# Moving scatters, norm steps and a softmax between engines in a fused attention, expert and graph kernel

## The diff under test

The twelve tiles of the last chunk, which were scattered behind the preparation of load 7, are scattered between the preparations of loads 2 to 7, with nine, six, seven, six, four and four tiles ahead of them. The norm steps of the last stage's first group stand behind four of the second group's eight gathers, and not behind all eight. In the attention's softmax the subtraction of the maximum becomes the bias of two exponentials on ScalarE, which add up the sum as well, and the multiplication by the reciprocal becomes two ScalarE instructions; VectorE keeps the maximum, its negative and the reciprocal.

```diff
-        TILES_BEFORE_LOAD = (6, 5, 5, 4, 4, 0)
+        TILES_BEFORE_LOAD = (9, 6, 7, 6, 4, 4)
...
             for q, tiles in zip(range(2, E0), TILES_BEFORE_LOAD):
                 for unit in range(unit, unit + tiles):
+                    if unit == CHUNK_T0[3]:
+                        pool.wait_ge(routed, 4)
                     scatter(unit // GT, unit % GT)
                 unit += 1 if tiles else 0
                 prepare(q, q, q % 2)
-            assert unit == CHUNK_T0[3]
-            pool.wait_ge(routed, 4)
+            assert unit > CHUNK_T0[3]
             for unit in range(unit, TILES):
                 scatter(unit // GT, unit % GT)
...
-            for par in range(2):
-                gather_y(At4(0, par))
+            gather_y(At4(0, 0))
+            gather_slots(At4(0, 1))
+            gather_rows(At4(0, 1), range(0, 2))
             norm2(At4(0, 0))
+            gather_rows(At4(0, 1), range(2, GT))
...
             def exp_w(g):
                 act.wait_ge(w_sub_done, g + 1)
-                act.activation(w_exp[:, :, :], w_sub[:, :, :], ACT.Exp).then_inc(w_exp_done, 1)
+                wait(act, w_rcp_done, g)
+                for b in range(2):
+                    act.activation(w_exp[:, b], bank[7][0:GT, b * NODES:(b + 1) * NODES], ACT.Exp, bias=w_neg[:, b:b + 1],
+                                   accum_out=w_sum[:, b:b + 1]).then_inc(w_exp_done, 1)
+
+            def prob(g):
+                act.wait_ge(w_rcp_done, g + 1)
+                wait(act, p_mm, g)
+                for b in range(2):
+                    act.activation(w_prob[:, b], w_exp[:, b], ACT.Copy, scale=w_rcp[:, b:b + 1]).then_inc(w_prob_done, 1)
...
                 copy_zv(GT * g + 2)
+                if g >= 1:
+                    prob(g - 1)
...
-                dve.tensor_tensor(w_sub[:, :, :], rows, w_max[:, :].unsqueeze(2).to_broadcast([GT, 2, NODES]),
-                                  ALU.subtract).then_inc(w_sub_done, 1)
-
-            def prob(g):
-                dve.wait_ge(w_exp_done, g + 1)
-                dve.tensor_reduce(w_sum[:, :], w_exp[:, :, :], AX.X, ALU.add).then_inc(w_sum_done, 1)
-                dve.wait_ge(w_sum_done, g + 1)
+                dve.tensor_scalar(w_neg[:, :], w_max[:, :], -1.0, None, ALU.mult).then_inc(w_sub_done, 1)
+
+            def one_over_sum(g):
+                dve.wait_ge(w_exp_done, 2 * (g + 1))
                 dve.reciprocal(w_rcp[:, :], w_sum[:, :]).then_inc(w_rcp_done, 1)
-                dve.wait_ge(w_rcp_done, g + 1)
-                dve.tensor_tensor(w_prob[:, :, :], w_exp[:, :, :],
-                                  w_rcp[:, :].unsqueeze(2).to_broadcast([GT, 2, NODES]), ALU.mult
-                                  ).then_inc(w_prob_done, 1)
```

More of the change, by code:

```diff
@@ L235, in program @@
         w_max = sb("w_max", [GT, 2])
-        w_sub = sb("w_sub", [GT, 2, NODES])
+        w_neg = sb("w_neg", [GT, 2])
         w_exp = sb("w_exp", [GT, 2, NODES])
@@ L338, in program @@
         w_exp_done = sem("w_exp_done")
-        w_sum_done = sem("w_sum_done")
         w_rcp_done = sem("w_rcp_done")
@@ L744, in _, with gather_slots @@
                 prepare(q, q - E0, q % 2)
-            def gather_y(g):
+            def gather_slots(g):
                 wait(pool, x2_done, g.n - 1)
@@ L756, in gather_y, with gather_rows @@
                 pool.sem_inc(pool_held, 1)
-                for j in range(GT):
+            def gather_rows(g, tiles):
+                for j in tiles:
                     for c in range(2):
@@ L761, in gather_y @@
                                                 IndirectOffsetOnAxis(ap=at, axis=0)).then_inc(yg_in[g.slot], 16)
+            def gather_y(g):
+                gather_slots(g)
+                gather_rows(g, range(GT))
             def norm2(g):
@@ L906, in _ @@
             exp_w(GROUPS - 1)
+            prob(GROUPS - 1)
             route_exp_of(2, 2)
@@ L1059, in p_to_columns @@
             def p_to_columns(g):
-                pe.wait_ge(w_prob_done, g + 1)
+                pe.wait_ge(w_prob_done, 2 * (g + 1))
                 pe.matmul(bank[7][:, P:P + GT], w_prob[:, :, :].rearrange("j g n -> j (g n)"),
@@ L1069, in route_ranks @@
                 if part < FIRST:
-                    pe.wait_ge(w_sub_done, ROUTE_AT[part] + 2)
+                    pe.wait_ge(w_exp_done, 2 * (ROUTE_AT[part] + 2))
                     to = bank[7][:, RANKS:]
@@ L1641, in _ @@
                 if g >= 1:
-                    prob(g - 1)
+                    one_over_sum(g - 1)
                 if g + 2 < GROUPS:
@@ L1721, in _ @@
             stats_x1(GROUPS - 2)
-            prob(GROUPS - 1)
+            one_over_sum(GROUPS - 1)
             add_x1(GROUPS - 1)
```

## The program it belongs to

```python
# 1: attention by an adjacency matrix, one softmax over the 64 nodes of each graph
q, k = jnp.split(X @ Wqk, 2, axis=-1); v = X @ Wv
w = inv_scale * mask * einsum('bid,bid->bi', q, einsum('bij,bjd->bid', adj, k * mask))
x = x + softmax(w, axis=1)[:, :, None] * v
# 2: eight experts, two picked for each token (sparsemixer), hidden size 512
h = gelu(xt @ w1[e]) * (xt @ w3[e]); out += comb[:, e:e+1] * (h @ w2[e])
# 3: three graph layers  adj @ (x @ W) + b, relu between them
# 4: one of 16 matrices for each graph, picked by the mean row:  gate * (x @ We[idx] + be[idx])
```

## The kernel as it stood

| | before |
|---|---|
| median of 3 runs | 1357.08 us |
| profiled execution, its own time | 1357.81 us |
| its span in the trace | 1355.9 us |
| PE busy | 1222.5 us (90%) |
| DVE busy | 789.8 us (58%) |
| POOL busy | 586.5 us (43%) |
| ACT busy | 533.8 us (39%) |
| mean granted TensorE clock | 0.964 |
| granted clock, 500 to 520 us | 0.82 |
| DVE and ACT busy, 30 to 120 us | 73.7 and 61.4 us |
| first norm steps of the last stage begin on POOL | 941.04 us |

### One profiled run, no edit

One profiled execution on the slowest core, in us unless ns is written; L12 is line 12 of the kernel. 1 busy time (PEld: TensorE's weight loads), 2 busy tenths in 40 slices (PEclk: granted clock), 3 DMA queues, 4 the chain that ended last, 5 costly groups with the idle time before them and its releaser, 6 DMA issues.

```text
span 1355.9 us, 28617 instructions
## 1 busy us (share of the span) xinstructions
PE 1222.5 (90%) x7190; PEld 1031.5 (76%) x7191; DVE 789.8 (58%) x2154; ACT 533.8 (39%) x1148; POOL 586.5 (43%) x856
## 2 busy tenths in 40 slices
PE   7988885998899969999999999995999998999974
PEld 6766664887788858888888888884777776777762
DVE  2788867677444424444444444443677776878762
ACT  4766654442223313333333333331455454454530
POOL 4556785466565684303303311006445454454310
PEclk9999988999999979999999999997999999999996
DMA  9668664456666656334424431113367776687746
GB/s 299 189 192 263 209 206 158 144 172 187 179 194 206 193 155 217 101 100 147 122 84 141 147 98 58 51 54 105 86 174 195 216 222 186 198 216 204 197 131 164
DMA packets 172363, 222.37 MB, mean 164 GB/s; under 512 B 34177, under 2 KB 131201, under 8 KB 172289
## 3 DMA queue, kind: packets, MB, share of 16 engines
q1 hardware_dynamic: 133632, 129.29, 32.8%
q0 software_dynamic: 38656, 92.30, 22.3%
HBM read 159.00 MB, written 62.52 MB: 163 GB/s over the span
## 4 chain that ended last, share of the span: by engine, by line
PE 50%; DVE 6%; issue 3%; POOL 1%; DMA 1%; ACT 1%; SPq 1%; DVEq 0%; POOLq 0%
PE bank L1132 26%; PE bank L1223 9%; PE bank L1209 5%; PE bank L1261 4%; PE bank L1156 3%; DVE work L1784 2%; PE bank L1124 1%; PE bank L1235 1%; POOL work L760 1%; DVE st L1799 1%; DVE work L1791 1%; ACT xg L953 1%; DVE w_lo L1859 1%; DVE w_lo L1865 1%; SPq L571 0%
## 5 line engine op out<-in xcount | busy, mean ns | idle before, releaser
L889 ACT ACTIVATE hsT_hi<-bank 128x512 fp32r<-128x512 f32 x135 | 80.7, 598 | 371.0 <-PE bank L1156 371.0
L1700 DVE TENSOR_TENSOR work<-bank,work 128x512 f32<-128x512 f32 x135 | 93.3, 691 | 174.3 <-PE bank L1132 87.3
L1223 PE MATMUL bank<-gw_sb,work 128*128 128x256 f32 x768 | 184.9, 388 | 0.0
L1132 PE MATMUL bank<-w_hi,xsT_hi 128*128 x540 | 182.0, 418 | 0.0
L1132 PE MATMUL bank<-w_lo,xsT_hi 128*128 x540 | 170.7, 398 | 0.0
L1132 PE MATMUL bank<-w_hi,xsT_lo 128*128 x540 | 168.5, 393 | 0.0
L1223 PEld LDWEIGHTS bank<-gw_sb,work 128*128 128x128 f32 x768 | 140.5, 191 | 17.3 <-ACT work L948 0.2
L679 POOL TENSOR_TENSOR w_lo<-work,w_hi 128x256 fp32r<-128x256 f32 x192 | 134.8, 733 | 38.2 <-issue 38.2
L760 POOL DMA_INDIRECT work<-ys_dram,slot_now x128 | 125.9, 984 | 49.2 <-issue 36.0
L646 POOL DMA_INDIRECT xs_dram<-xg,slot_now x128 | 126.7, 990 | 38.4 <-issue 32.5
L670 POOL DMA_DIRECT2D w_hi<-in_w x48 | 35.6, 759 | 248.6 <-PE bank L1132 248.6
(11 more groups left out here) (187 smaller groups left out, 2275.1 us busy)
## 6 DMA issues: line engine op xcount, KB each, us to landing
work<-in_we SPq DMA_DIRECT2D x128, 256.0 KB, 2.9
work<-in_w POOLq DMA_DIRECT2D x48, 512.0 KB, 6.2
w_hi<-in_w POOLq DMA_DIRECT2D x48, 512.0 KB, 5.6
work<-xs_dram SPq DMA_DIRECT2D x135, 128.0 KB
ys_dram<-work SPq DMA_DIRECT2D x135, 128.0 KB
work<-in_x SPq DMA_DIRECT2D x16, 512.0 KB, 6.6
x_dram<-work SPq DMA_DIRECT2D x16, 512.0 KB, 3.0
n_dram<-work SPq DMA_DIRECT2D x16, 512.0 KB, 3.7
```

What stands on the lines that cost most here:

```text
L889: act.activation(hsT_hi[:, i.slot], bank[0][:, :], ACT.Copy).then_inc(hsT_hi_ready, 1)
L1132: mm = pe.matmul(to, a[:, k * P:(k + 1) * P], w[:, ds(w_columns + k * n, n)], start=(a is hi and w is w_hi and k == 0), stop=(a is lo and ...
L1223: mm = pe.matmul(bank[2 + pair][:, j * D:(j + 1) * D], hT[:, 2 * pair + j, k], gw_sb[:, layer, k], start=(k == 0), stop=(k == KD - 1))
L1700: dve.tensor_tensor(h_sb[:, i.slot], bank[4 + i.slot][:, :], g_sb[:, i.slot], ALU.mult).then_inc(h_done, 1)
```

## Forecast, written ahead of the run

The prediction costed TensorE's waits in three stages, with VectorE the fuller engine in attention: 1357.1 - 13.1 - 2 - 3.5 - 1 = 1337.5 us. It forecast 1338 us, between 1330 and 1346 us.

## Timing with the edit

The kernel now needs 1.7% less time.

The kernel after takes 1333.22 us (median of 4 runs, 1331.70 to 1334.28), beside 1356.25 us before (median of 4, 1353.16 to 1357.68): a ratio of 0.9832, 95% interval 0.9811 to 0.9854. That is 23.0 us, or 1.7%.

The account below looks back on a forecast made before the run.

Parts of the forecast that it names:

- The wait at the boundary goes altogether, 13.1 us: Expert stage, between its two parts: TensorE's whole wait for gathered rows goes once the last 24 scatters move forward, 13.1 us.
- 2 us more for the clock behind the wait: Expert stage, after the gap: TensorE ran below full clock (0.82 between 500 and 520 us), costing about 2 us more.
- 3.5 us from the norm steps: Start of the last stage: norm steps placed between the eight gathers start some 3.5 us sooner, saving 3.5 us.
- 1 us from the softmax: Attention stage: relief of the fuller VectorE counts a little, partly given back by two more hops between engines, 1 us gained.
- The feared way to slower, ScalarE held up for VectorE's reciprocal: Attention: waiting ScalarE delays later copies and norm tiles 1.4 us in each of 16 groups, 22 us, about 1359; slower 0.03.

## Afterwards

### Why the prediction was right, and where a term was off

The forecast was 1338 us; the kernel took 1333.2 us, within the stated range and 4 us better than the sum. The main cause of the 23 us is one wait: TensorE stood still for 13.1 us in the middle of the expert stage, because the first gathered rows of the second part could be loaded only after the very last scatter, and the last 24 scatters stood on GpSimd's queue behind a preparation of weights. With the slower tile right behind it, that wait cost 15.4 us. With only the scatters moved forward the kernel took 1340.6 us instead of 1356.2, 15.7 us less, and TensorE waited for nothing between 400 and 560 us.

- **The wait at the boundary goes altogether, 13.1 us: right.** With the scatters alone moved the expert stage fell from 686.9 to 672.0 us. GpSimd had the room, as the idle times ahead of its preparations told. Before the change these were 10.2, 5.6, 9.8, 6.9, 2.1 and 13.6 us for loads 2 to 7, and the tiles added there, three, one, two, two, none and four at some 2.6 us each, fit into every one of them. The one ahead of load 7 shrank from 13.6 to 3.3 us; with the scatters alone moved the preparation of load 8 began 12.6 us earlier and still had to wait for TensorE. The room has an end. With all twelve tiles ahead of load 7 the weights came late, TensorE waited 3.84 us, and the kernel took 1344.0 us.
- **2 us more for the clock behind the wait: right.** Before, the first tile behind the wait took 7.2 us and the others 4.86; the granted clock was 0.82 from 500 to 520 us there and 1.00 after the change. 13.1 and 2.3 make 15.4 of the 15.6 us by which the stage became shorter.
- **3.5 us from the norm steps: right.** They start with the statistics, TensorE's wait fell from 15.10 to 11.61 us, and with this part alone the kernel was 0.29% faster (0.17% to 0.41%), some 3.9 us. The gathers put off behind them delayed nobody: behind that point the kernel took 408.7 us, within the 407.6 to 410.8 of kernels that had them in the old order.
- **1 us from the softmax: the right sign, and too small.** This is the term that was mis-sized. The softmax alone gave 5.0 us (0.38%). The step that failed was to say of VectorE's relief that it "counts a little, partly given back by two more hops between engines". The way through the softmax did get longer: its instructions add up to some 2.2 us a group, where they had been 1.6. But nothing was given back where TensorE waits for the probabilities: 11.4 us, beside 10.0 to 11.6 in the four kernels with the old softmax. The wait that counted was the one beside it, for the dot products, which VectorE does between the routing's small steps: 12.3 us (11.4 with the softmax alone), beside 14.5 to 18.4. The change took 0.66 us of busy time a group off VectorE (0.28, 0.27 and 0.30 gone, 0.19 new). In the eight groups from the fourth to the twelfth, where VectorE was nearly full (105.2 us of 120), that is 5.3 us of work, and they became 5.7 us shorter: it came back whole. In the last four groups, where VectorE was busy for 27.6 us of 44, none of it did (58.2 us before, 58.3 with the softmax alone). When two useless instructions of 0.25 and 0.30 us were put on VectorE off the softmax's chain, the eight groups took 101.9 us, against 103.0 before and 97.3 with the change, and the gain in time fell from 0.38% to 0.11%.
- **The feared way to slower, ScalarE held up for VectorE's reciprocal: not seen.** ScalarE waited for it three times in the stage, 3.9 us in all, where 22 us had been priced. ScalarE had room for its extra 13.3 us: from 30 to 120 us it was busy for 61.4 us before and for 72.3 with the softmax on it. VectorE had 73.7 and then 71.3 there, so the two are now equally full, and the next piece of work moved that way can't count on the same return.
- **The rest.** The part behind the first matmul of the last stage was 1.9 us shorter in the profiled pair, but kernels that are the same there differ by 3.2 us among themselves (407.6 to 410.8), so nothing is claimed for it. The sum of the three alone, 15.7, 4.8 and 5.0, is 25.5 us against 23.0 measured together; each of these is uncertain by about 2 us to either side, so whether a little is lost when they meet stays open.

The Trainium skill, "DMA: Bandwidth & Descriptors", section "Latency and other measured facts", puts the first byte of a DMA that GpSimd issues at about 1 us, and names as the reason the work of emitting its descriptors. The trace has something near it: each indirect DMA keeps GpSimd busy for 0.97 us, with 0.30 us between two, so 24 of them are some 31 us of queue. A plain load of weights keeps it busy for 0.76 us. When the first byte moves, no view here shows.

The Trainium skill, "ScalarE: Activation LUTs", section "Rules for kernel authors", budgets about 0.3 us for an activation whose bias comes from an array, and 0.83 ns for an element, which is 0.35 us for 64 as an estimate. The trace has 0.29 us for the exponential and 0.33 for the copy, which takes its scale and not a bias from an array, a little less than that, and beside them a separate instruction of 0.19 us to read out each sum, which the section does not price.

### What to carry to other kernels

Look for the last item of a stream that a later stage waits for, and ask what stands ahead of it on its engine's queue. If the stages before have idle time ahead of each of their waits, spread the items there, each share no larger than the idle time that the profile shows. A lump that is larger than the idle time in its place makes something else late, even if it ends in time itself: here 31 us of scatters stood where 13.6 us were idle, and it cost 3.4 us.

A wait in the profile is shortened at the engine that ends last in those very groups. Where that engine is nearly full, work taken off it counts whole, even if the chain that is being rebuilt gets longer by it. In the next groups, where it has idle time, the same saving counts for nothing, so read its busy share by stretches before pricing the relief.

### What was not expected of the hardware

- The price of a stop of TensorE goes on behind it: after 13.1 us of idle time the next row tile took 7.2 us instead of 4.86, and after 3.84 us pairs of matmuls took 1.05 us instead of 0.62. The windows view has the granted clock of both stretches, 502 to 507 us of the kernel before and 478 to 482 us of the one with all twelve tiles ahead of load 7:

```profile
502.00:507.00 5.00, 4.79 (x13) 3.83 (x14) 0.42 (x1) 0.98 (x2) 4.74 (x7) 0.50 0.29 86
```

```profile
478.00:482.00 4.00, 3.52 (x12) 3.03 (x13) 1.02 (x2) 0.87 (x2) 2.54 (x4) 0.50 0.37 131
```

  The clock, 0.50 and 0.50, is at its lower level (1.2 GHz) in both. The second case is the surprise, as the stop was so short.
- A sum taken along with an activation is not free: for each of the 32 exponentials a read of the accumulator took 186 ns more, so that the two exponentials of a group cost 0.95 us where one over both halves had cost 0.30.
